# Adding the second expert's rows by accumulating transfers in the last result chunks

### Which function is being tuned?

```python
x = x + attention(layernorm(x), Wq, Wk, Wv)           # causal, one head
def ffn(x):                                           # x is the layernorm of the rows above
    shared = (silu(x @ wg_s) * (x @ wu_s)) @ wd_s * 0.1
    affinity = sigmoid(x @ centroids.T)
    top_idx = top_k(affinity + gate_bias, 2)
    weights = affinity[top_idx] / (sum + 1e-9)
    routed = sum over the two experts e of weights[e] * ((silu(x @ wg[e]) * (x @ wu[e])) @ wd[e])
    return shared + routed
x = x + ffn(layernorm(x))
```

### What does the change do?

In chunks 4 to 7 SyncE loads only the first expert's rows. GpSimd, behind its last scatter, waits until all scatters have landed and the shared parts of three batches are added, and then issues four transfers that add the second expert's rows from HBM onto `res` in SBUF, chunk 7 first and chunk 4 last. DVE waits for a chunk's transfer and adds the first expert's rows. For chunks 6 and 7 the two halves of the last shared part are added each in front of its own chunk. ScalarE issues the stores of chunks 0 to 2 between its last activations. PE gets ten matmuls of 512 columns whose result is not used, between the last shared gate and up projections and the down projection.

```diff
--- before.py
+++ after.py
@@ -208,6 +208,7 @@
         both = [chunk_at(every_row, 0), chunk_at(every_row, 1), chunk_at(w_raw[:].rearrange("p k n -> p (k n)"), 0),
                 ahead[:, 0], ahead[:, 1]] + [behind_tiles[:, k] for k in range(CHUNKS - 5)]
         AHEAD = 5
+        SECOND_ADDED = range(4, CHUNKS)
 
         bank = ctx.enter_context(nc.psum_tensor("bank", [P, 8, 512], F32))
 
@@ -254,6 +255,7 @@
         pe_y = sem("pe_y"); a_y = sem("a_y")
         sc_y = [sem(f"sc_y{k}") for k in range(RING)]
         ld_both = [sem(f"ld_both{n}") for n in range(CHUNKS)]; real_done = sem("real_done")
+        second_added = [sem(f"second_added{n}") for n in range(CHUNKS)]
         f_part = sem("f_part"); f_done = sem("f_done")
         stored = sem("stored")
 
@@ -383,13 +385,17 @@
             for k in range(RING):
                 sp.wait_ge(sc_y[k], sp.snap(((real_tiles + (RING - 1 - k)) >> 3) << 4, min_val=16 * (2 * TILES // RING),
                                             max_val=16 * (ROUTED + RING - 1) // RING))
+            def read_results(n):
+                parts = slice(0, 1) if n in SECOND_ADDED else slice(0, 2)
+                sp.dma_start(both[n][:, :, parts, :], both_v[n][:, :, parts, :]).then_inc(ld_both[n], 16)
+
             for n in range(AHEAD):
-                sp.dma_start(both[n], both_v[n]).then_inc(ld_both[n], 16)
+                read_results(n)
             sp.wait_ge(pe_gu, ROUTED)
             for k in range(RING):
                 sp.wait_ge(sc_y[k], 16 * len(range(k, ROUTED, RING)))
             for n in range(AHEAD, CHUNKS):
-                sp.dma_start(both[n], both_v[n]).then_inc(ld_both[n], 16)
+                read_results(n)
             sp.wait_ge(stored, 16 * CHUNKS)
 
 
@@ -524,6 +530,13 @@
                 pool.wait_ge(a_y, j + 1)
                 g.indirect_dma_start(expert_out, bass.IndirectOffsetOnAxis(dest[:, k:k + 1], 0),
                                      y_sb[:, k, :], None, bounds_check=RESULTS - 1, oob_is_err=False).then_inc(sc_y[k], 16)
+
+            pool.wait_ge(d_shared, 2 * (B - 1))
+            for k in range(RING):
+                pool.wait_ge(sc_y[k], 16 * len(range(k, ROUTED, RING)))
+            for n in reversed(SECOND_ADDED):
+                g.dma_start(res[:, n * CT:(n + 1) * CT, :], both_v[n][:, :, 1, :],
+                            accum_op=ALU.add).then_inc(second_added[n], 16)
 
 
         @block.scalar
@@ -725,13 +738,19 @@
 
             pipelined([(2, tile_hi), (0, silu), (-1, hidden_hi), (-2, keep_results)])
 
-            for half in range(HALVES):
-                shared_silu(last, half)
+            def store(n):
+                act.wait_ge(f_done, n + 1)
+                act.dma_start(out_chunks[n], res[:, n * CT:(n + 1) * CT, :]).then_inc(stored, 16)
+
+            shared_silu(last, 0)
+            store(0)
+            store(1)
+            shared_silu(last, 1)
+            store(2)
             for half in range(HALVES):
                 shared_hi(last, half)
-            for n in range(CHUNKS):
-                act.wait_ge(f_done, n + 1)
-                act.dma_start(out_chunks[n], res[:, n * CT:(n + 1) * CT, :]).then_inc(stored, 16)
+            for n in range(3, CHUNKS):
+                store(n)
 
 
         @block.vector
@@ -875,8 +894,8 @@
                 hi, lo = hs_parts[b % 2]
                 sub(lo[:, half, :], hs_of[b][:, half, :], hi[:, half, :]).then_inc(hs_split, 1)
 
-            def add_shared(b):
-                for n in range(2):
+            def add_shared(b, parts=range(2)):
+                for n in parts:
                     dve.wait_ge(pe_down, 2 * b + n + 1)
                     r = res[:, BT * TURN[b] + 2 * n:BT * TURN[b] + 2 * n + 2, :].rearrange("p t d -> p (t d)")
                     v.scalar_tensor_tensor(out=r, in0=bank[:, DOWN[b] + n, :], scalar=SHARED_RATIO, in1=r,
@@ -1068,6 +1087,10 @@
             def add_results(n):
                 r = res[:, n * CT:(n + 1) * CT, :]
                 dve.wait_ge(ld_both[n], 16)
+                if n in SECOND_ADDED:
+                    dve.wait_ge(second_added[n], 16)
+                    v.tensor_tensor(r, r, both[n][:, :, 0, :], ALU.add).then_inc(f_done, 1)
+                    return
                 v.tensor_tensor(r, r, both[n][:, :, 0, :], ALU.add).then_inc(f_part, 1)
                 dve.wait_ge(f_part, n + 1)
                 v.tensor_tensor(r, r, both[n][:, :, 1, :], ALU.add).then_inc(f_done, 1)
@@ -1080,10 +1103,11 @@
             for half in range(HALVES):
                 shared_lo(3, half)
             add_results(5)
-            add_shared(3)
-            dve.wait_ge(d_shared, 2 * B)
-            add_results(6)
-            add_results(7)
+            for n in range(2):
+                dve.wait_ge(second_added[6 + n], 16)
+                add_shared(3, [n])
+                dve.wait_ge(d_shared, 2 * B - 1 + n)
+                add_results(6 + n)
 
 
         @block.tensor
@@ -1382,6 +1406,8 @@
             for half in range(HALVES):
                 gate(last, half)
                 up(last, half)
+            pe.wait_ge(a_y, ROUTED)
+            stay_awake(7, 10)
             shared_down(last)
 
 
```

### What does the profiler show before the change?

The page is one execution under the profiler, slowest core; times in us unless marked ns, Lnnn a source line. Parts: engine busy times, 40 slices in busy tenths (PEclk is TensorE's granted clock), DMA queues, the critical chain, the costliest instruction groups (busy, mean ns, idle before and its releaser), DMA issues.

```text
span 229.5 us, 4996 instructions
## 1 busy us (share of the span) xinstructions
PE 195.5 (85%) x1348; PEld 170.7 (74%) x1348; DVE 156.7 (68%) x588; ACT 144.8 (63%) x358; POOL 130.1 (57%) x156
## 2 busy tenths in 40 slices
PE   0597899977978999899889938999999999998580
PEld 0585676866667868876558837999999999997370
DVE  2468757445998499757879924767666666667955
ACT  2467594779486766662983401788888888885300
POOL 4659999047926721752477730276777676667100
PEclk9999999999999999999999997999999999999976
DMA  6984557223981700267032226466665646367495
GB/s 210 341 231 143 164 173 210 69 71 89 317 282 59 288 24 3 92 166 293 27 109 75 92 73 184 126 180 177 206 194 167 172 118 184 109 203 279 135 323 182
DMA packets 32043, 37.55 MB, mean 164 GB/s; under 512 B 3965, under 2 KB 28433, under 8 KB 31505
## 3 DMA queue, kind: packets, MB, share of 16 engines
q1 hardware_dynamic: 25760, 24.61, 36.9%
q0 software_dynamic: 3792, 8.43, 10.0%
q10 hardware_dynamic: 2464, 4.19, 5.4%
HBM read 22.49 MB, written 16.70 MB: 171 GB/s over the span
## 4 chain that ended last, share of the span: by engine, by line
PE 50%; DVE 26%; ACT 9%; issue 8%; DMA 4%; POOL 2%; DVEq 0%; ACTq 0%; POOLq 0%
PE bank L289 14%; PE bank L291 13%; PE bank L290 13%; PE bank L1343 4%; ACT xn L550 3%; DVE pT L773 2%; PE bank L1367 2%; DMA expert_out<-y_sb,dest 2%; ACT w_hi L536 2%; DMA res<-in_L_attn_x_dram 2%; PE bank L1093 1%; DVE qT L773 1%; DVE nbias L924 1%; DVE res L882 1%; PE bank L1115 1%
## 5 line engine op out<-in xcount | busy, mean ns | idle before, releaser
L525 POOL DMA_INDIRECT expert_out<-y_sb,dest x47 | 46.7, 994 | 32.2 <-issue 18.4
L773 DVE TENSOR_TENSOR gT_lo<-bank,gT_hi 128x256 fp32r<-128x256 f32 x47 | 19.9, 424 | 19.0 <-ACT gT_hi L710 18.7
L289 PE MATMUL bank<-w_hi,gT_lo 128*128 x94 | 30.2, 322 | 0.0
L487 POOL DMA_INDIRECT expert_rows<-rows,slot_u x24 | 24.0, 1002 | 9.3 <-issue 7.5
L291 PE MATMUL bank<-w_hi,gT_hi 128*128 x94 | 26.5, 281 | 0.0
L290 PE MATMUL bank<-w_lo,gT_hi 128*128 x94 | 26.3, 280 | 0.0
L710 ACT ACTIVATE gT_hi<-bank 128x256 fp32r<-128x256 f32 x47 | 17.6, 377 | 10.8 <-PE bank L1343 10.8
L724 ACT ACTIVATE y_sb<-bank,gate 128x256 f32<-128x256 f32 x47 | 22.3, 474 | 2.0 <-PE bank L291 0.6
L467 POOL TENSOR_TENSOR w_lo<-w_raw,w_hi 128x768 fp32r<-128x768 f32 x10 | 18.2, 1837 | 6.5 <-ACT w_hi L536 6.5
L714 ACT ACTIVATE sg<-bank 128x128 f32<-128x128 f32 x47 | 13.0, 277 | 9.3 <-PE bank L291 9.3
L1343 PE MATMUL bank<-ident,ring 128*128 128x128 f32 x94 | 17.8, 272 | 0.8 <-DVE gT_lo L773 0.8
(11 more groups left out here) (231 smaller groups left out, 681.1 us busy)
## 6 DMA issues: line engine op xcount, KB each, us to landing
ring<-expert_rows SPq DMA_DIRECT2D x47, 129.0 KB, 2.4
expert_rows<-padding SPq DMA_DIRECT2D x1, 2064.0 KB, 9.2
res<-in_L_attn_x_dram SPq DMA_DIRECT2D x4, 512.0 KB, 6.7
x2T_kept<-x2T SPq DMA_DIRECT2D x2, 1024.0 KB, 7.5
out_dram<-res ACTq DMA_DIRECT2D x8, 256.0 KB, 6.3
behind_tiles<-expert_out SPq DMA_DIRECT2D x3, 512.0 KB, 4.6
rows<-in_L_ffn_wg_dram SPq DMA_DIRECT2D x8, 128.0 KB, 2.3
rows<-in_L_ffn_wu_dram SPq DMA_DIRECT2D x8, 128.0 KB, 2.4
```

Source lines behind the costliest of these rows:

```text
L289: pe.matmul(acc, lo, rhi, start=first, stop=False)
L487: g.indirect_dma_start(expert_rows, bass.IndirectOffsetOnAxis(slot_u[:, b // (B - 1), c, t:t + 1], 0), rows_of[b][:, c, t, :], None).then_ ...
L525: g.indirect_dma_start(expert_out, bass.IndirectOffsetOnAxis(dest[:, k:k + 1], 0), y_sb[:, k, :], None, bounds_check=RESULTS - 1, oob_is_e ...
L773: return v.tensor_tensor(dst, src, hi.bitcast(F32), ALU.subtract)
```

### How long did it take before?

| what | before |
|---|---|
| median of 3 runs | 231.66 us (231.42 to 233.59) |
| the profiled execution | 231.26 us, span 229.5 us |
| PE busy | 195.5 us, 85% of the span |
| DVE busy | 156.7 us, 68% |
| ScalarE busy | 144.8 us, 63% |
| GpSimd busy | 130.1 us, 57% |
| share of the chain that ended last | PE 50%, DVE 26%, ACT 9%, issue 8%, DMA 4% |

### What happened to the run time?

New time over old: 1.0457, so slower.

The changed kernel takes 242.55 us (median of 4 runs, 241.2 to 243.86) against 231.75 us before on the same chip: a ratio of 1.0457, 95% interval 1.0396 to 1.0519. The profiled execution took 241.47 us, with a span of 239.8 us.

The account below looks back on a forecast made before the run. The prediction took a serial tail of shared matmuls, DVE's low parts, down projection, last adds and store as the bound. +4.7 - 2.1 = +2.6 us gave about 234.2, stated as 234.0 us, range 230.0 to 237.5.

Parts of the forecast that it names:

- the mechanism: DVE, in program order, reaches chunk 4 at about 216.0 and waits for its accumulating transfer ahead of low parts PE needs.
- start of the down projection later: Shared down projection after chunk 4's wait, one add and two low parts: starts at 223.5 instead of 218.75, 4.7 us late.
- from that start to DVE's last add shorter: DVE's final adds: chunk 6 finished during the down projection, chunk 7 keeps one add; 2.1 us saved.
- last store: End of the kernel: the last store lands about 2.6 us after DVE's last add; no change counted.
- the landing of the fourth transfer: Chunk 4's accumulating transfer on the DMA engines: lands 2 to 3 us after its issue, near 221.5.
- The issue: GpSimd issuing four accumulating transfers: 1.0 to 1.3 us each, the fourth out at about 219.
- The start: GpSimd's accumulating transfers: issued only after all scatters have landed, 214.5 by SyncE's own issue.
- the dummy matmuls: PE before the down projection: warm clock would save some 1.6 us, but they end near 217.5, so nothing counted.

### Why the prediction missed the size

The direction was right, slower, and so was the mechanism; the size was not: 234.0 us was forecast, in a range of 230.0 to 237.5, and the kernel takes 242.55 us. The main cause of the slowdown is that DVE, in program order, waits 11.24 us for chunk 4's accumulating transfer ahead of two operations that the last down projection needs: they form the low parts, what is left of the hidden rows when their rounded high parts are taken off. With the four accumulating transfers taken out and all else of the change kept, the kernel took 229.99 us against 233.23 us of the kernel before beside it (ratio 0.9874, interval 0.9795 to 0.9952).

From the last scaled routed result to the end, the profiled tail went from 19.6 to 28.0 us. The terms, counted from that result:

| term | forecast | measured |
|---|---|---|
| start of the down projection later | +4.7 | +10.6 (8.81 before, 19.44 after) |
| from that start to DVE's last add shorter | -2.1 | -2.2 (8.15 before, 5.93 after) |
| last store | 0 | 0.0 (2.6 before and after) |
| sum | +2.6 | +8.4 |

**The step that failed: the landing of the fourth transfer.** The prediction had four transfers issued from 214.5 on at 1.0 to 1.3 us each, and the last one landing 2 to 3 us behind its issue, near 221.5. The issue was sized well: 4.57 us for four, and the last was out at 221.80. The start was 0.9 us late, counted from the last scaled result (5.44 us after it, against 4.58 us for SyncE's loads before), since the first transfer began at 217.23. The landing was what failed: 229.18, which is 7.4 us and not 2 to 3 us after GpSimd was done. I had taken the landing of a single transfer and had not added up the work on the DMA engines. No row of the kernel before bore this term out. Its trace had the warning: between 215 and 219 us, where loads and stores share the engines, they took medians of 5.5 and 6.5 us from issue to landing (KB each, then us):

```profile
out_dram<-res ACTq DMA_DIRECT2D x5, 256.0 KB, 6.5
behind_tiles<-expert_out SPq DMA_DIRECT2D x2, 512.0 KB, 5.5
```

**What that work is.** The four transfers of 1.05 MB take 7.0 to 7.3 us of all 16 engines, some 150 GB/s, where plain copies of the same rows take 3.2 us. In the changed kernel, from 217.2 to 229.2 us, the queues of GpSimd (q0), of SyncE's loads (q1) and of the stores (q10) have:

```profile
q0 software_dynamic: 1088, 1.05, 58.3%
q1 hardware_dynamic: 816, 0.79, 24.3%
q10 hardware_dynamic: 423, 0.40, 9.8%
```

Of these 12.0 us that is 7.0, 2.9 and 1.2 us, 11.1 us of work from first issue to last landing. It also shows that small packets alone are not the reason: all of these are under 2 KB, and a packet of the accumulating transfers took 103 ns (58.3% of 16 engines' 12.0 us, over 1,088) where one of the loads took 57 ns.

The fourth transfer landed 9.64 us after its issue. With plain copies in the same place and the same loads beside them it was 6.78 us, so accumulating in place of copying is worth 2.9 us of it; with the first expert's loads held back until the accumulating transfers were done it was 6.97 us, at 188 GB/s with the engines still full, so sharing with the loads is worth 2.7 us. Each of these two is one run.

The Trainium skill, page "DMA: Bandwidth & Descriptors", section "Anatomy of one DMA — SWDGE (gpsimd) path", fits a GpSimd transfer as about 2.0 us plus bytes over 436 GB/s; for 256 KB that is an estimate of 2.6 us. This case's traces do not agree, with other transfers beside each one: accumulating transfers of 256 KB took 4.9 to 9.6 us from issue to landing.

**The order turns the landing into lost time.** With DVE forming the low parts first and then finishing chunks 6, 7, 5 and 4, the fourth transfer landed just as late (9.39 us) and the kernel took 234.41 us, a ratio to before of 1.005 (0.9998 to 1.0101). With only the order of the four transfers turned round, chunk 4 first, DVE's wait fell to 5.68 us and the kernel took 236.44 us, a ratio of 1.0228 (1.0061 to 1.0395) where the change as made has 1.0457. Before the change chunk 4 needed no such wait: both its rows were requested by 204.7 us, ahead of the last tiles, and the change moved the second rows behind the last scatter to 219.54. This is why even plain copies at that place took 239.75 us in one run, with a wait of 8.4 us: of the 10.6 us by which the down projection starts later, 8.5 us stay with plain copies and only 2.1 us go.

**The gains were real.** From the start of the down projection to DVE's last add the change saved 2.2 us, as forecast: chunk 6 is finished while PE works and chunk 7 keeps one add. The prediction counted nothing for the dummy matmuls, which was right here: PE idled 11.81 us behind them and the granted clock was 0.50, the 1.2 GHz level, when the down projection began. Without the accumulating transfers the gap was 1.21 us and the clock 1.00, the 2.4 GHz level, and the 24 matmuls took 3.1 us, against 4.6 us before.

### What carries over to other kernels?

An accumulating transfer takes an add off the vector engine and puts work on the DMA engines, here 7.0 us for 1.05 MB where plain copies had 3.2 us: add up the engine time of all queues in the stretch before believing in a landing time of 2 to 3 us. An engine that works in program order must not wait for a late transfer ahead of work that another engine needs; put the waits in the order in which the data lands, and issue first what is waited for first. Data that was already being loaded early should not be moved behind the last producer to save one add.

### What was not expected of the hardware?

- Accumulating transfers from HBM onto SBUF moved 1.05 MB in 1,088 packets and 7.0 us of all 16 engines; plain copies of the same rows by the same queue had 320 packets and 3.2 us. SyncE's plain loads beside the accumulating transfers, in packets as small, took 57 ns a packet against their 103 ns.
- A single accumulating transfer of 256 KB, with 1.6 us of engine time, landed 8.33 us after its issue, while 1.31 MB of loads and 0.68 MB of stores went through the same engines. The Trainium skill, page "DMA: Bandwidth & Descriptors", section "Queues, rings and completion order", has each engine take turns between its queues packet by packet. The run agrees so far as the transfer was long under way while the other queues took 78% of the engines; that the turns are the reason was not tried.
- GpSimd took 4.57 us to issue four accumulating transfers and 2.95 us for four plain copies of the same size.
